# Decoder layer: bf16 maxima parts made before one joint transposition, query split, gate steps and GpSimd tables placed anew

### Which function is being tuned?

```python
x = x + attn(layernorm(x))          # 4 x 256 x 128; 16 heads of 64, causal, softmax over the query axis
x = x + cross_attn(layernorm(x), ctx)
x = x + moe(layernorm(x))           # 8 experts, the best two, hidden 512

def cross_attn(query, ctx):         # 16 heads of 8, for each of the 4 batches
    Q, K, V = query @ Wq + bq, ctx @ Wk + bk, ctx @ Wv + bv
    scores = einsum('bhqd,bhkd->bhqk', Q, K) / sqrt(8)
    return (softmax(scores, -1) @ V).reshape(b, sq, 128) @ Wo + bo

def moe(x):
    scores = x @ Wr + br
    weights = softmax(where(in_top_2(scores), scores, -inf))
    return sum(weights[:, i] * (relu(x_i @ W1[i] + b1[i]) @ W2[i] + b2[i]) for i in range(8))
```

### What does the change do?

- The maxima are split in three bf16 parts on VectorE before they are turned (`split_max`, on 128 partitions of 32 values), for every batch. One set of bf16 matmuls by the identity turns all parts at once to 48 rows; ScalarE copies them to `m_part`, and two DMAs instead of six stack them. The splits after the turn (16 partitions of 256, on GpSimd for batch 0, on VectorE for 1 to 3) go. VectorE's first maximum of a batch no longer waits for the turn of the batch before; `split_max` does.
- The turn of batch 2 stands one group later.
- The split of the last batch's queries goes from VectorE to GpSimd, ahead of its weight differences.
- The exponential of the gates ("EX") is a step of its own, one group after "RT"; "WT" and the first "X" stand one group later; W2 and WS steps change places. In batches 1 and 2 some of the turns and copies of the output are placed half a group earlier or later.
- GpSimd makes `pick`, `wgt_p` and the router weights one stage earlier, waits for the gates before its second `first_low`, and takes a mean with `subtract` instead of an own negated copy.

```diff
@@ -128,7 +128,6 @@
         mv = sb("mv", [P, 3, NT, 2])
         rstd = sb("rstd", [P, 3, NT])
         tmp8 = sb("tmp8", [P, 3, NT])
-        negm = sb("negm", [P, 3, NT])
         x_hi, k_part = overlay([("x_hi", 1024, F32R)], [("k_part", 3 * NT * P, BF16)])
         k_part = k_part[:, :].rearrange("p (i n) -> p i n", i=3)
         k_st = sb("k_st", [P, HP, NT * P], BF16)
@@ -140,9 +139,9 @@
         q_part = q_part[:, :].rearrange("p (i n) -> p i n", i=3)
         x_p = [w[:, :].rearrange("p (r n) -> p r n", r=2) for w in (x_hi, x_lo)]
         mneg = sb("mneg", [P, TPB, H])
-        m_f = sb("m_f", [H, S])
-        m_r = sb("m_r", [H, S])
-        m_part = sb("m_part", [H, 3, S], BF16)
+        m_rest = sb("m_rest", [P, TPB, H])
+        m_split = sb("m_split", [P, TPB, 2, 3, HP], BF16)
+        m_part = sb("m_part", [3 * H, S], BF16)
         o_raw = sb("o_raw", [P, 4, S])
         k_r = o_raw[:, :, :].rearrange("p a n -> p (a n)")
         yT = o_raw[:, 0:2, :].rearrange("p a n -> p (a n)")
@@ -198,7 +197,7 @@
         s_qpart, s_qfree = sem("s_qpart"), sem("s_qfree")
         s_qst = [sem(f"s_qst{b}") for b in range(B)]
         s_mst = [sem(f"s_mst{b}") for b in range(B)]
-        s_mx, s_mx_ev, s_mpart = sem("s_mx"), sem("s_mx_ev"), sem("s_mpart")
+        s_mx, s_mx_ev, s_msplit = sem("s_mx"), sem("s_mx_ev"), sem("s_msplit")
         s_st, s_px, s_pv, s_pv_ev = sem("s_st"), sem("s_px"), sem("s_pv"), sem("s_pv_ev")
         s_mv3, s_n3 = sem("s_mv3"), sem("s_n3")
         s_wdiff, s_wr = sem("s_wdiff"), sem("s_wr")
@@ -216,7 +215,7 @@
         MAXIMA = (((2, 5), (1, 1, 1, 2, 2, 1, 1), (3, 0), (1, 1, 2, 2, 1), (3, 5)),
                   ((3, 5), (1, 2, 1, 2, 2, 1, 1), (B, 0), (1, 1, 2, 2), (B, 4)),
-                  ((B, 4), (1, 3, 1, 4), (B + 1, 0), (1, 2, 2, 2), (B + 1, 3)),
+                  ((B, 4), (1, 3, 1, 4), (B + 1, 0), (1, 2, 2, 2), (B + 1, 4)),
                   ((B + 1, 4), (1, 3, 2, 2), (B + 2, 0), (3, 2, 3), (B + 2, 3)))
 
@@ -272,13 +271,14 @@
             if b == last:
                 units = [("oq0", b - 1), ("oq1", b - 1)]
             tail = {}
-            for g, unit in zip(((0, 0, 1, 2, 3, 5, 6), (2, 3, 4, 5, 5), (1, 2, 3, 4, 4), (1, 2))[b], units):
+            for g, unit in zip(((0, 0, 1, 2, 3, 5, 6), (2, 3, 4, 4.5, 5), (1, 2, 3, 3.5, 4), (1, 2))[b], units):
                 tail.setdefault(g, []).append(unit)
             more = {(1, 6): [("WS", 0, 0)], (2, 1): [("WS", 0, 1)], (2, 6): [("WS", 0, 2)], (2, 7): [("NT", 0)],
-                    (3, 0): [("RT", 0)], (3, 2): [("GT", 0)], (3, 3): [("WT", 0), ("W2", 0, 0)], (3, 4): [("X", 0), ("WS", 0, 3)]}
+                    (3, 0): [("RT", 0)], (3, 1): [("EX", 0)], (3, 2): [("GT", 0), ("W2", 0, 0)], (3, 3): [("WS", 0, 3)],
+                    (3, 4): [("WT", 0)], (3, 5): [("X", 0)]}
             for g in range(HP):
                 maxima_now, turn = max_plan.get((B + b, g), ([], []))
-                slot = [("CS", b, g, 0)] + maxima_now[:1] + [("CS", b, g, 1)]
+                slot = [("CS", b, g, 0)] + tail.get(g - 0.5, []) + maxima_now[:1] + [("CS", b, g, 1)]
                 if b == 0:
                     slot += tail.get(g, [])
                 if g in (2, 4, 6):
@@ -293,7 +293,7 @@
                   (0, 1): [("CS", last, 7, 0), ("CS", last, 7, 1), ("oT0", last - 1)],
                   (0, 2): [("oT1", last - 1)], (0, 3): [("CO", last, 3), ("wo", last - 1)],
                   (1, 0): [("oq0", last)], (1, 1): [("oT0", last)], (1, 2): [("oq1", last)], (1, 3): [("oT1", last)],
-                  (2, 0): [("wo", last)], (4, 0): [("NT", 1)], (4, 2): [("RT", 1)], (5, 1): [("GT", 1)],
+                  (2, 0): [("wo", last)], (4, 0): [("NT", 1)], (4, 2): [("RT", 1)], (5, 0): [("EX", 1)], (5, 1): [("GT", 1)],
                   (6, 1): [("WT", 1)], (9, 1): [("YO", 0, 0)], (9, 2): [("YO", 0, 1)]}
         for k in range(2 * NE + 1):
             slot = [("YE", 0, 0), ("YE", 0, 1)] if k == NE + 1 else []
@@ -366,13 +366,6 @@
             if b >= 1:
                 eng.wait_ge(s_qst[b - 1], 16 * 12)
             split(eng, step, [q_part[:, i, :] for i in range(3)], q_f[:, :], q_r[:, :], s_qpart, 3 * b)
-
-        def split_m(eng, step, b):
-            eng.wait_ge(s_misc_ev, misc_at[("mT", b)] + 1)
-            if b >= 1:
-                eng.wait_ge(s_mst[b - 1], 16 * 6)
-            split(eng, step, [m_part[:, i, :] for i in range(3)], m_f[:, :], m_r[:, :], s_mpart, 3 * b)
-
         def load_qkv(eng, i):
             eng.dma_start(w_in[:, 768 * i:768 * (i + 1)].rearrange("p (hh n) -> p hh n", hh=2),
@@ -419,12 +412,11 @@
                                      ).then_inc(s_qst[b], 16)
             def stack_m(b):
-                sp.wait_ge(s_mpart, 3 * (b + 1))
+                sp.wait_ge(s_misc_ev, misc_at[("mT", b)] + 1)
                 for par in range(2):
-                    for part in range(3):
-                        r = 64 * par + MAX_ROW + part
-                        sp.dma_start(q_st[b][r:r + 1, :, S * par:S * par + S],
-                                     m_part[8 * par:8 * par + 8, part, :]).then_inc(s_mst[b], 16)
+                    r = 64 * par + MAX_ROW
+                    sp.dma_start(q_st[b][r:r + 3, :, S * par:S * par + S], m_part[24 * par:24 * par + 24, :]
+                                 ).then_inc(s_mst[b], 16)
             stack_q(0)
             stack_q(1)
@@ -496,7 +488,6 @@
             def rsqrt_of_var(n, t0, cnt):
                 step(pool.tensor_scalar(tmp8[:, n, t0:t0 + cnt], mv[:, n, t0:t0 + cnt, 1], EPS_LN, None, ALU.add))
                 step(pool.tensor_tensor(rstd[:, n, t0:t0 + cnt], tmp8[:, n, t0:t0 + cnt], half[:, 0:cnt], ALU.pow))
-                step(pool.tensor_scalar(negm[:, n, t0:t0 + cnt], mv[:, n, t0:t0 + cnt, 0], -1.0, None, ALU.mult))
 
@@ -540,8 +531,8 @@
                 pool.wait_ge(s_in, TPB * (b + 1))
                 rsqrt_of_var(n, TPB * b, TPB)
                 for t in range(TPB * b, TPB * b + TPB):
-                    pool.tensor_scalar(norm[:, t, 0:cols], resid[:, t, 0:cols], negm[:, n, t:t + 1],
-                                       rstd[:, n, t:t + 1], ALU.add, ALU.mult).then_inc(s_norm, 1)
+                    pool.tensor_scalar(norm[:, t, 0:cols], resid[:, t, 0:cols], mv[:, n, t, 0:1],
+                                       rstd[:, n, t:t + 1], ALU.subtract, ALU.mult).then_inc(s_norm, 1)
             def norm_2(b):
@@ -552,7 +543,7 @@
             def norm_3(b):
-                pool.wait_ge(s_mv3, TPB * (b + 1))
+                pool.wait_ge(s_misc, misc_at[("n2T", b)] + 1)
                 step(pool.memset(norm[:, TPB * b:TPB * b + TPB, LAST:D], 1.0))
                 norm_batch(2, b, s_mv3, s_n3, LAST)
@@ -578,17 +569,7 @@
             norm_2(0)
             split_q(pool, step, 0)
-            norm_2(1)
-            split_q(pool, step, 1)
-            norm_2(2)
-            pool.wait_ge(s_t_lo, HP * B)
-            pool.memset(q_mem1[:, :].bitcast(F32), 0.0).then_inc(s_qfree, 1)
-            split_m(pool, step, 0)
-            split_q(pool, step, 2)
-            norm_2(3)
-            pool.wait_ge(s_misc, misc_at[("PJ", B - 1)] + 1)
             pool.memset(b2_sb[:, :], 0.0).then_inc(s_zero, 1)
-            pool.memset(wgtT[:, :].bitcast(F32), 0.0).then_inc(s_zero, 1)
             step(pool.memset(pick_f[:, :], 0.0))
             for r in (0, LOW):
                 step(pool.affine_select(out=pick_f[:, :], in_=pick_f[:, :], compare_op=ALU.not_equal, fill=1.0,
@@ -597,6 +578,16 @@
             pool.memset(wgt_p[:, :, :].bitcast(F32), 0.0).then_inc(s_pick, 1)
             pool.wait_ge(s_wr, 48)
             pool.tensor_tensor(wr_sb[0:LAST, :], wr_sb[0:LAST, :], wr_last[0:LAST, :], ALU.subtract).then_inc(s_pick, 1)
+            norm_2(1)
+            split_q(pool, step, 1)
+            norm_2(2)
+            pool.wait_ge(s_t_lo, HP * B)
+            pool.memset(q_mem1[:, :].bitcast(F32), 0.0).then_inc(s_qfree, 1)
+            split_q(pool, step, 2)
+            norm_2(3)
+            pool.wait_ge(s_misc, misc_at[("PJ", B - 1)] + 1)
+            pool.memset(wgtT[:, :].bitcast(F32), 0.0).then_inc(s_zero, 1)
+            split_q(pool, step, 3)
             for i in range(3):
                 first_weights(i)
             norm_3(0)
@@ -604,11 +595,13 @@
             first_weights(3)
             first_weights(4)
             norm_3(1)
+
+            pool.wait_ge(s_wgt, 1)
             first_low(1)
+            second_weights(0)
+            first_low(2)
             for i in range(5, NE):
                 first_weights(i)
-            first_low(2)
-            second_weights(0)
             norm_3(2)
             first_low(3)
             second_weights(1)
@@ -810,15 +803,16 @@
             def max_turn(b):
                 misc(("mT", b))
-                pe.wait_ge(s_mx_ev, 16 * b + 16)
+                pe.wait_ge(s_msplit, b + 1)
                 for i in range(TPB):
-                    last = pe.transpose(ps[0:H, 7, P * i:P * i + P], mneg[:, i, :], ident[:, :])
```

(34 more changed lines are left out.)

### Where does the old version spend its time?

The page is one execution under the profiler, slowest core; times in us unless marked ns, Lnnn a source line. Parts: engine busy times, 40 slices in busy tenths (PEclk is TensorE's granted clock), DMA queues, the critical chain, the costliest instruction groups (busy, mean ns, idle before and its releaser), DMA issues.

```text
span 339.9 us, 5390 instructions
## 1 busy us (share of the span) xinstructions
PE 301.2 (89%) x1852; PEld 210.5 (62%) x1869; DVE 213.1 (63%) x444; ACT 192.8 (57%) x525; POOL 100.6 (30%) x138
## 2 busy tenths in 40 slices
PE   6789999999989897988568878569799999999995
PEld 2677677877866675656224444125578868778884
DVE  4678564656396858763877872435566686666662
ACT  2679767478456653573436776357556545444442
POOL 7991460310032006500730517210746410000000
PEclk9999999999999999999879999779999999999999
DMA  8800035511000100010814640000000000000001
GB/s 247 180 2 1 3 46 66 64 14 42 6 2 0 48 1 3 3 42 24 324 28 119 194 118 6 0 0 0 2 1 0 2 0 1 17 15 0 2 1 31
DMA packets 15039, 14.06 MB, mean 41 GB/s; under 512 B 2771, under 2 KB 11043, under 8 KB 15011
## 3 DMA queue, kind: packets, MB, share of 16 engines
q1 hardware_dynamic: 13428, 12.92, 15.1%
q10 hardware_dynamic: 1584, 0.80, 0.9%
HBM read 9.94 MB, written 0.52 MB: 31 GB/s over the span
## 4 chain that ended last, share of the span: by engine, by line
PE 72%; DVE 18%; issue 3%; ACT 3%; POOL 2%; DMA 1%; another core or an unknown queue 0%; DVEq 0%; ACTq 0%; POOLq 0%
PE ps L654 7%; PE ps L655 7%; PE ps L656 7%; PE ps L728 6%; PE ps L761 4%; PE ps L842 4%; PE ps L773 4%; PE ps L934 4%; PE ps L935 4%; PE ps L936 4%; PE ps L806 4%; DVE mneg L1298 4%; PE ps L827 2%; PE ps L735 2%; PE ps L763 2%
## 5 line engine op out<-in xcount | busy, mean ns | idle before, releaser
L1052 ACT ACTIVATE p<-ps,negmax 128x256 f32<-128x256 f32 (+1 forms) x128 | 52.7, 426 | 25.3 <-DVE negmax L1267 24.8
L1371 DVE SCALAR_TENSOR_TENSOR hid_lo<-ps,hid_hi 128x512 fp32r<-128x512 f32 x64 | 43.7, 689 | 35.6 <-ACT hid_hi L1116 35.2
L1298 DVE TENSOR_REDUCE mneg<-ps 128x2 f32<-128x512 f32 x64 | 42.1, 682 | 15.6 <-PE ps L806 14.8
L1116 ACT ACTIVATE hid_hi<-ps 128x512 fp32r<-128x512 f32 x64 | 37.5, 598 | 24.7 <-PE ps L656 24.7
L1081 ACT ACTIVATE px<-ps 128x512 f32<-128x512 f32 x64 | 35.1, 596 | 21.5 <-PE ps L827 18.5
L1267 DVE TENSOR_REDUCE negmax<-ps 128x2 f32<-128x512 f32 (+1 forms) x48 | 32.9, 686 | 19.6 <-PE ps L730 12.5
L806 PE MATMUL ps<-k_st,q_mem 128*128 128x256 bf16 x128 | 25.3, 282 | 11.6 <-DVE mneg L1298 10.8
L1038 ACT CAST t_hi<-ps 128x512 fp32r<-128x512 f32 x32 | 18.8, 592 | 19.5 <-PE ps L656 18.5
L1052 ACT ACTIVATION_READ_ACCUMULATOR p<-ps,negmax 128x1 f32 x128 | 26.7, 208 | 0.0
L654 PE MATMUL ps<-x_hi,w_hi 128*128 128x512 f32 x64 | 25.5, 398 | 0.9 <-issue 0.9
L934 PE MATMUL ps<-hid_hi,w_hi 128*128 128x512 f32 x64 | 26.0, 406 | 0.0
(11 more groups left out here) (191 smaller groups left out, 673.2 us busy)
## 6 DMA issues: line engine op xcount, KB each, us to landing
w_raw<-in_L_ffn_W SPq DMA_DIRECT2D x1, 2048.0 KB, 8.4
w_last<-in_L_ffn_W SPq DMA_DIRECT2D x8, 256.0 KB, 5.8
k_st<-k_part SPq DMA_DIRECT2D x12, 128.0 KB
q_mem<-q_part SPq DMA_DIRECT2D x48, 32.0 KB
w_in<-in_L_attn_W_qkv ACTq DMA_DIRECT2D x2, 384.0 KB, 6.2
w_in<-in_L_attn_W_qkv SPq DMA_DIRECT2D x2, 384.0 KB, 6.6
resid<-in_x SPq DMA_DIRECT2D x2, 256.0 KB, 4.1
p<-in_L_attn_W_o SPq DMA_DIRECT2D x1, 512.0 KB, 8.0
```

Source lines behind the costliest of these rows:

```text
L1052: last = act.activation(dst, bank[:, n * i:n * i + n], ACT.Exp, bias=negmax[:, kt, h:h + 1], accum_out=psums[:, kt, h:h + 1])
L1116: act.activation(hid[0][:, c, :], ps[:, hidden_banks[NC * k + c], :], ACT.Relu).then_inc(s_ha, 1)
L1298: dve.tensor_reduce(mneg[:, qt, :].rearrange("p (r g) -> p r g", r=2)[:, :, g], ps[:, max_bank[("MX", b, u)], :].rearrange("p (h k) -> p h ...
L1371: dve.scalar_tensor_tensor(hid[1][:, c, :], ps[:, hidden_banks[NC * k + c], :], 0.0, hid[0][:, c, :].bitcast(F32), ALU.max, ALU.subtract). ...
```

### What were the times without the change?

| what | value |
|---|---|
| time, median of 3 | 341.18 us |
| time of the profiled execution | 341.69 us |
| its span | 339.9 us |
| mean granted TensorE clock | 0.978 |
| PE busy (matmul) | 301.2 us, 89% |
| DVE busy | 213.1 us, 63% |
| ACT busy | 192.8 us, 57% |
| POOL busy | 100.6 us, 30% |
| chain that ended last | PE 72%, DVE 18%, issue 3%, ACT 3%, POOL 2%, DMA 1% |

### What was predicted before the run?

Between 130 and 230 us TensorE's order was taken to bound the kernel. 5 + 2.5 + 2.4 - 1.2 + 1 - 1.5 + 3 = 11.2 us, less 2 us for returning waits, gave 9 us lower: 332 us, range 328 to 337.5.

### Faster or slower?

Change in run time: -2.9%.

The changed kernel took 331.42 us (median of 4 runs, 330.67 to 337.79) beside 341.13 us before (4 runs, 338.60 to 343.06). The ratio is 0.9712, 95% interval 0.9628 to 0.9797. The profiled execution took 330.67 us, its span is 328.8 us (before 339.9), its mean granted clock 1.0 (before 0.978). The run of 337.79 us had a mean clock of 0.973 and counts as slow; the ratio leaves such runs out, the medians do not.

The account below looks back on a forecast made before the run.

Parts of the forecast that it names:

- TensorE's wait for the scores' exponentials px, 2.5 us: At the router's gates: placing the gates' exponential a group later frees ScalarE; 2.5 us of a 2.8 us wait gained.
- its wait for the gates, 2.4 us: At the turned gates: with WT a group later, TensorE's 2.7 us wait for the gates falls by 2.4 us.
- The uncovered path to the first expert, 1.2 us: First X right before the experts' first H: path matmul, gating, cast, low part no longer covered; plus 1.2 us.
- 5 us of the waits for maxima: 130 to 230 us: four short split operations and no query split on VectorE remove 5 of 8.6 us waiting.
- 1.5 us for the splits: Before the turns of the maxima: four splits now stand in front of them, costing plus 1.5 us.
- 2 us had been taken off: Taken off the summed gain of 11.2 us: 2 us for waits that come up again behind those removed.
- 1 us from the norms: In the norms: one operation less in each, and a memset outside it; minus 1 us.
- 3 us of the 6 from the clock: Behind the waits, value matmuls took 1.94 instead of 1.07 us; shorter waits bring back 3 of about 6 us.
- The way to no gain: Strongest way to no gain or slower, ending at 343 us; chances 0.13 within 1%, 0.03 slower.
- the split before the turn blocks TensorE: At each turn of the maxima: the split before it blocks TensorE with nothing beside it; no separate size given.
- the uncovered path to the first expert drops the clock: Before the first H: the uncovered path drops the clock as the experts begin; no separate size given.
- GpSimd is late with the low weights: At the experts: GpSimd, now waiting for the gates, delivers their low weights late; no separate size given.

### Why was the prediction right in its sum, and where its steps were not?

332 us was forecast and 331.42 measured, in the range of 328 to 337.5. The main cause of the measured gain is that the gate steps stand later in the in-order queues: TensorE no longer waits there, and together with the rest of the change its clock stayed up in most runs. With these steps alone put back the changed kernel took 339.87 us, 8.5 of the 9.7 us. That the sum came out is in part luck. Its terms for the gate steps and the clock come to 6.7 us (2.5 + 2.4 - 1.2 + 3), and the gate steps were worth 8.5; all else comes to 2.5 us (5 - 1.5 + 1 - 2), and the rest of the change alone brought 1.2 us, with an interval that includes no gain at all.

- *TensorE's wait for the scores' exponentials px, 2.5 us; its wait for the gates, 2.4 us.* Right: 3.1 us became 0.7, 2.7 became 0.3. ScalarE had stood 3.3 us at the gates' exponential, which itself takes 0.2 us, and TensorE behind it.
- *The uncovered path to the first expert, 1.2 us.* Nearly: the waits for the gated input `x_f` and for the first expert's first matmul rose from 1.2 to 2.0 us.
- *5 us of the waits for maxima, less 1.5 us for the splits.* This is the step that failed. The waits for maxima did fall by 4.7 us, and the four short splits take 0.85 us together, as forecast. But other waits took their place: 1.8 us for the last queries' DMAs, whose issue takes 7.9 us in a row, and 1.7 us more at the turns; for such waits 2 us had been taken off. What was left did not bring the router forward: the old maxima and query code, in an execution whose clock stayed up, reached it at 206.20 us, the changed kernel at 206.82. The 3.9 us by which the first trace of the change led here (206.82 beside 210.75 us) are covered by the clock of the one execution before (0.83 from 160 to 180 us): the same code with the clock at 1.00 led by 4.5 us. With the new code ahead of the router the clock fell at 195 to 205 us instead, to 0.81 to 0.85, in three of four traces, and these reached the router at 207.91 to 208.37 us. With the maxima's old order put back alone the kernel took 333.41 us, with the query split back on VectorE 332.69 us, and neither is clear of the changed kernel's interval.
- *1 us from the norms.* Wrong in sign. The negation of 0.24 us went, but the normalising operation, now with `subtract` and the mean taken from `mv`, takes 0.82 us instead of 0.46 (medians), twice in each norm, and TensorE's wait for it before the routing rose from 1.2 to 1.5 us.
- *3 us of the 6 from the clock.* The direction is right, the size low: by the estimate from the runs below it was 5 to 6 us. In the profiled execution the clock was at 1.00 throughout, but not in each run: one of the four had a mean clock of 0.973 and took 337.79 us. Filling the two waits at the gates with matmuls, which takes away none of what TensorE waits for, brought the clock there from 0.74 to 1.00, the value matmuls from 1.94 to 1.07 us, and the way from the router to the first expert from 17.3 to 14.3 us. The median went from 339.87 to 336.47 us, but on two chips: by the ratios to the kernel before it is 1.3 us, inside the noise. The Trainium skill, page "TensorE: Matmul & The Clock Gate", section "What's actually happening", says that a hardware monitor sets the clock by how busy TensorE has been lately, at 1.2 or 2.4 GHz; the filled waits agree with it, and 1.94 beside 1.07 us is about the ratio of the two.
- *The way to no gain: the split before the turn blocks TensorE, the uncovered path to the first expert drops the clock, GpSimd is late with the low weights.* The first came at a size of 1.2 us. The second did not show in the changed kernel's trace, but with the maxima's old order put back the clock fell to 0.50 from 220 to 225 us, right behind that path, with no wait over 1.2 us since the router; what sets this off was not tested. The third did not come: behind the first expert TensorE nowhere waited for low weights.

The parts do not add up: the gate steps alone on the kernel before bring 3.9 us, all the rest alone 1.2 us (ratio 0.9963, its interval holds 1), both together 9.7. The missing 4.6 us look like the clock. Its mean over all runs was 0.979 before, 0.981 with the gate steps alone and 0.980 with all the rest alone, and with both together 0.995 to 1.0 in three runs of four. For the kernel before, 337.34 us at a mean clock of 0.988 and 342.13 us at 0.970 make 2.7 us for 0.01; for the changed one, 330.67 us at 1.0, 332.10 at 0.995 and 337.79 at 0.973 make 2.6 us. By an estimate from such runs the two kernels are some 4 us apart at the same clock, and the other 5 to 6 us of the 9.7 come with it. Why it takes both parts is argued only. In the trace of the gate steps alone the wait for the gates is still 1.3 us, and the clock behind it falls. One reason is visible. GpSimd works at the first weights' low parts there, beside two small operations of VectorE on the way to the gates: the subtraction takes 1.23 us (0.17 in the changed kernel, where GpSimd waits for the gates), the cast 1.22 us (0.16):

```profile
209.02 1.23 DVE L1336 TENSOR_TENSOR gate<-top 128x4 f32<-128x4 f32 x1
...
212.12 1.22 DVE L1341 CAST top_f<-top_i 128x8 f32<-128x8 uint32 x1
```

From the router to the first expert that trace takes 13.5 us, the changed kernel's 11.9. GpSimd's wait was not taken out alone, nor was the form of the norm changed alone.

### What carries over to other kernels?

Where a small chain of several engines (here the best two, an exponential, the gates) stands in the queues of engines that also feed TensorE, put each of its steps one piece of work later than its input: it is the place in the queue, not the 0.2 us of the exponential, that costs. Count a wait of TensorE in the middle of dense work with the clock behind it, which in the traces here cost as much (3.0 us) as the waits did (2.4 us), and before crediting a stretch to a change compare its granted clock in both traces. An operation moved to remove a wait only pays if what stands next in line, here 7.9 us of DMA issue, is not as late.

### What did the runs show of the hardware?

- With waits of 1.8 and 2.7 us and dense work between them TensorE's granted clock was 0.74 over 20 us; with matmuls without use in the same waits it was 1.00. Long waits are not needed for it: with the maxima's old order put back it was 0.50 over 5 us with no wait over 1.2 us in the 12 us before.
- The clock differs from one execution of a kernel to the next: the changed kernel had mean clocks of 0.973 to 1.0, and some 2.6 us went with 0.01 of it.
- Small VectorE operations took far longer beside GpSimd's: 0.17 to 1.23 us for 128 by 4 values, 0.16 to 1.22 us for 128 by 8, 0.29 to 1.18 us for a cast of 128 by 256. The Trainium skill, page "SBUF — State Buffer", section "Terms", says that both engines share a pair of ports which one instruction holds to its end; the durations agree, as the loser's time grew by up to about one GpSimd operation (1.3 us).
- GpSimd's two-step normalisation of 128 by 128 values took 0.46 us as add and multiply with the negated mean in a tile of its own, and 0.82 us as subtract and multiply with the mean read where it stands beside the variance. Which of the two differences does it was not tried.
- Twelve DMAs of 32 KB from one queue took 7.9 us to issue, 0.61 us in the median of one.
